# Moving the output projection, the weight splits and the first value projection to other steps of an attention loop

## The chip, the cores and the metric

The kernel runs on one core of one Trainium2 chip. The metric is the time of one execution on the device in microseconds (us), taken as the median of several runs. The core has five engines that run side by side and meet at semaphores: TensorE (PE, matmuls), VectorE (DVE), ScalarE (ACT), GpSimd (POOL) and SyncE (SP, which here issues nearly all DMAs).

## The reference, cut to what matters

One decoder layer over `x` of shape (4, 1024, 256): causal self-attention with rotary embedding, a cross-attention that gathers keys and values, and a feed-forward block with fake quantisation, each followed by a residual and a layer norm. The change touches the self-attention alone:

```python
q = (x @ wq.T + bq).reshape(Bx, Sx, H, DK).transpose(0, 2, 1, 3)   # 16 heads of 64
k = (x @ wk.T + bk).reshape(Bx, Sx, H, DK).transpose(0, 2, 1, 3)
v = (x @ wv.T + bv).reshape(Bx, Sx, H, DV).transpose(0, 2, 1, 3)
q, k = _rope(q, k)
scores = jnp.einsum('bhqd,bhkd->bhqk', q, k)
scores = jnp.where(causal[None, None], -jnp.inf, scores)
attn = jax.nn.softmax(scores / math.sqrt(DK), axis=-1)
out = jnp.einsum('bhqk,bhkd->bhqd', attn, v)
return out.transpose(0, 2, 1, 3).reshape(Bx, Sx, H * DV) @ wo.T + bo
x = _layernorm(x + attention(x))
```

## The kernel before

**Tiling.** A group `i` (16 of them, `GROUPS`) is four heads of one of the four batch entries; it is worked as two pairs of heads, n = 2i (p = 0) and n = 2i + 1 (p = 1), 32 pairs in all. A pair has 12 score units `s(n, u)` (128 keys by up to 512 queries, both heads), worked in six steps m = 0 to 5, two units each. In a step PE computes two score units and a small matmul that subtracts the row maximum (`scores` L492, `shift` L500); ACT takes the exponential into `probs` (`exponentials`, L649); POOL zeroes the triangle on the diagonal units (`mask_probs`, L913) and adds the probabilities up for the denominator (`add_probs`, L931 and L934); PE multiplies the probabilities of the step before with the values (`weigh`, L516).

**Work for other pairs, woven in.** Behind these in each step stand the uses of `step_uses(n, m)`:

- the row maxima of the next pair, in nine chunks c = 0 to 8 (`CHUNKS_AT` gives steps 1 to 4 three, two, two and two): PE computes a chunk (`max_chunk`, L459), ACT copies it to `chunks` (`copy_chunk`, L593), DVE masks it (L785) and reduces it (`maximum`, L791 and L796). DVE then forms `negmax` (`negate`, L803), PE turns it into rows (`max_row`, L471) at the end of the pair, and ACT copies them (`copy_row`, L584).
- in step 1 the denominators of the pair before: PE sums (`sums`, L528, kind "den"), ACT copies them to `drow`, which is `rden` (`spread_sums`, L663), and issues two DMAs; DVE inverts them in step 2 (`invert`, L808); SP spreads them by DMA over the partitions; DVE normalises in step 4 (`normalise`, L816).
- at most one full unit per step, by the table `FULL_AT`: `("qk", u)`, a quarter of the query and key projection of a later group (12 matmuls of 512 columns; ACT copies it, `stage`, L631; DVE rotates it, `rotate`, L734 and L738; POOL finishes it, `turn`, L950 and L951, after the next step's `add_probs`); `("v", u)`, half of the value projection of the next group (24 matmuls of 256 columns; ACT copies it, `values`, L638); `("out", u)`, half of the output projection of the group before (16 matmuls of 256 columns, L443; DVE adds it to `y`, `residual`, L826). For the first group other tables hold: `FIRST_FULL_AT` for n = 0, `FIRST_V_AT` for n = 1.

**PSUM.** Scores, chunks, maxima, projections, sums and outputs all share a ring of three slots (`SLOTS`) in the order that `slot_order` writes out. The k-th use waits until the (k-3)-th has been read: `s` by ACT's exponential, `max` by ACT's copy, `den` by ACT's copy, `out` by DVE's residual (`wait_slot`). In step 1 the order within the step is

```python
return ([full] if full else []) + chunks[:-1] + sums + chunks[-1:]
```

and in the other steps the chunks and then the full unit.

**Splits.** The weights of a group's projections (`qk` in two pieces, `v` in one) and the transposed inputs of a new batch entry (`x`, four pieces, for the groups 4, 8 and 12 only) come as fp32 pieces of 256 KB into three buffers `raw`. ACT rounds a piece to a high part (`high_x` L608, `high_qk` L615, `high_v` L622), DVE takes the rest as a low part (`low`, L743). In a step ACT does them between the exponentials and the copies of `step_uses`; DVE does them last in the step. `splits_at` says in which step. SP loads the pieces in the order of `splits_of`, and a load waits for the split of the piece three before it; SP works through one list, in which after three loads come the DMAs that put the rotated queries and keys into `operands` (`stack`, L322), the other loads, the output weights and the spreading of the inverses. The program for PE, ACT, DVE and POOL runs each engine in one fixed order through the same loops over n and m. The cross-attention and the feed-forward block follow when attention is done.

Of the kernel before, what the change touches and what calls it, by code (L numbers as in the profile page):

```python
# [20 lines left out]
NG = H // GH  # L21
GROUPS = B * NG
KT = E // P
# [11 lines left out]
STEPS = NU // 2  # L35
CHUNKS_AT = [range(0, 0), range(0, 3), range(3, 5), range(5, 7), range(7, 9), range(0, 0)]
LAST_CHUNKS = 4
# [1 line left out]
V_UNITS = 2  # L39
OUT_UNITS = 2  # L40
FULL_AT = [[("qk", 2), None, ("qk", 3), ("v", 0), None, ("v", 1)],
           [("out", 0), None, ("out", 1), ("qk", 0), None, ("qk", 1)]]
FIRST_FULL_AT = [("qk", 0), None, ("qk", 1), ("qk", 2), ("qk", 3), None]
FIRST_V_AT = [0, 2]
TERMS = 4
TURNS = 2
MBUF = 3
# [1 line left out]
X_PIECES = 2 * KT  # L49
# [27 lines left out]
def full_at(n, m):  # L77

    i, p = divmod(n, 2)
    if n == 0:  # L80
        return FIRST_FULL_AT[m] and ("qk", 1, FIRST_FULL_AT[m][1])
    if n == 1 and m in FIRST_V_AT:
        return "v", 1, FIRST_V_AT.index(m)
    if not FULL_AT[p][m]:
        return None
    kind, u = FULL_AT[p][m]
    group = i - 1 if kind == "out" else i + 1 + p
    return (kind, group, u) if 0 <= group < GROUPS else None


def turned_after(n, m):

    return full_at(n, m - 1) if m else full_at(n - 1, STEPS - 1) if n else None


def step_uses(n, m):

    full = full_at(n, m)
    chunks = [("max", n + 1, c) for c in CHUNKS_AT[m]] if n + 1 < PAIRS else []
    if m == 1:  # L100
        sums = [("den", n - 1, 0)] if n else []
        return ([full] if full else []) + chunks[:-1] + sums + chunks[-1:]
    return chunks + ([full] if full else [])
# [15 lines left out]
def split_order():  # L119

    order = [("x", 0, piece) for piece in range(X_PIECES)] + [("qk", 1, kt) for kt in range(KT)] + [("v", 1, 0)]
    for i in range(GROUPS - 2):
        order += splits_of(i)
    return order


def splits_of(i):

    weights = [("qk", i + 2, kt) for kt in range(KT)] + [("v", i + 2, 0)]
    if (i + 2) % NG:  # L130
        return weights
    x = [("x", (i + 2) // NG, piece) for piece in range(X_PIECES)]
    return x[:KT] + weights[:KT] + x[KT:] + weights[KT:]


def splits_at(n, m):

    i, p = divmod(n, 2)
    if n == 0 and m == STEPS - 1:
        return [("v", 1, 0)]  # L140
    if p == 0 or i + 2 >= GROUPS:
        return []
    pieces = splits_of(i)
    if len(pieces) == KT + 1:
        return {0: pieces[:KT], STEPS - 1: pieces[KT:]}.get(m, [])
    return {0: pieces[:KT], 1: pieces[KT:2 * KT], LAST_CHUNKS: pieces[2 * KT:3 * KT], STEPS - 1: pieces[3 * KT:]}.get(m, [])


def attention(nc, dram, y, psum):

    ctx = ExitStack()
    with ctx:
# [111 lines left out]
        pieces = {use: k for k, use in enumerate(split_order())}  # L264
# [35 lines left out]
        def _(sp):  # L300
# [54 lines left out]
            for i in range(GROUPS):  # L355
                n = 2 * i
                if i:
                    spread_inverses(n - 1)
                splits = splits_of(i) if i + 2 < GROUPS else []
                for kind, k, piece in splits[:RAW]:  # L360
                    load_piece(kind, k, piece)
                if i + 1 < GROUPS:
                    sp.wait_ge(s_rot, TURNS * QK_UNITS * (i + 2))
                    if i:
                        sp.wait_ge(s_s, NU * n)
                    stack(n + 2, ALL, s_ops[(n + 2) % OBUF])
                    sp.wait_ge(s_s, NU * (n + 1))
                    stack(n + 3, ALL, s_ops[(n + 3) % OBUF])
                for kind, k, piece in splits[RAW:]:
                    load_piece(kind, k, piece)  # L370
                if i:
                    sp.wait_ge(s_out, OUT_UNITS * i)
                    sp.dma_start(wo[:, :, :], dram["wo"][i % NG]).then_inc(s_wo, 16)
                spread_inverses(n)
# [203 lines left out]
        def _(act):  # L578
# [8 lines left out]
            def copy_chunk(n, c):  # L587

                k = NCH * n + c
                act.wait_ge(s_m, k + 1)  # L590
                if k >= MBUF:
                    act.wait_ge(s_mread, PARTS * (k + 1 - MBUF))
                nc.scalar.activation(chunks[k % MBUF][:, :, :], slot("max", n, c)[:, :, :], ACT.Copy, scale=-1.0)\  # L593
                  .then_inc(s_mcopy, 1)
# [15 lines left out]
            def high_qk(i, kt):  # L610

                k = pieces["qk", i, kt] - X_PIECES
                act.wait_ge(s_raw[k % RAW], 16 * (k // RAW + 1))
                act.wait_ge(s_qk_done, QK_UNITS * i)
                nc.scalar.activation(wqk_hi[:, kt, :], raw[k % RAW][:, :], ACT.Copy).then_inc(s_high, 1)  # L615
# [60 lines left out]
                high_x(0, piece)  # L676
            for kt in range(KT):
                high_qk(1, kt)
            for c in range(NCH):
                copy_chunk(0, c)  # L680
            copy_row(0)
            for n in range(PAIRS):
                i, p = divmod(n, 2)
# [30 lines left out]
        def _(dve):  # L714
# [26 lines left out]
            def low(src, hi, lo, k):  # L741
                dve.wait_ge(s_high, k + 1)
                V.tensor_tensor(lo, src, hi.bitcast(F32), ALU.subtract).then_inc(s_split, 1)  # L743
# [10 lines left out]
            def low_qk(i, kt):  # L754
                k = pieces["qk", i, kt]
                dve.wait_ge(s_qk_done, QK_UNITS * i)
                low(raw[(k - X_PIECES) % RAW][:, :], wqk_hi[:, kt, :], wqk_lo[:, kt, :], k)

            def low_v(i):
                k = pieces["v", i, 0]  # L760
                dve.wait_ge(s_v_done, V_UNITS * i)
                src = raw[(k - X_PIECES) % RAW][:, :].rearrange("p (k c) -> p k c", k=KT)
                low(src, wv_hi[:, :, :], wv_lo[:, :, :], k)
# [93 lines left out]
                low_x(0, piece)  # L857
            for kt in range(KT):
                low_qk(1, kt)
            dve.wait_ge(s_const, 16 * 3)  # L860
            dve.wait_ge(s_set, 7)
            spread_value_bias()
# [4 lines left out]
            for n in range(PAIRS):  # L867
                i, p = divmod(n, 2)
                for m in range(STEPS):
                    for kind, k, u in step_uses(n, m):  # L870
                        if kind == "max":
                            maximum(k, u)
                        elif kind == "out":
                            residual(k, u)
                    if m == 2 and n:
                        invert(n - 1)
                    if m == LAST_CHUNKS:
                        if n + 1 < PAIRS:
                            negate(n + 1)
                        if n:  # L880
                            normalise(n - 1)
                    if full_at(n, m) and full_at(n, m)[0] == "qk":
                        rotate(full_at(n, m)[1], full_at(n, m)[2])
                    for kind, k, piece in splits_at(n, m):
                        if kind == "x":
                            low_x(k, piece)
                        elif kind == "qk":
                            low_qk(k, piece)
                        else:
                            low_v(k)  # L890
                    if m == STEPS - 1:
                        if i % NG == 0:
                            add_bias(i // NG, p)
                        if p == 0 and i >= NG and i % NG == 1:
                            for half in range(2):
                                row_statistics(i // NG - 1, half)
                        if p == 0 and i >= NG and i % NG >= 2:
                            normalise_rows(i // NG - 1, i % NG - 2)
# [1559 lines left out]
```

## Time and profile before

| | |
|---|---|
| median of 3 runs | 2189.6 us (2189.22 to 2191.06) |
| the profiled execution | 2191.06 us, span 2189.3 us |
| attention, first operands to the last residual | about 0 to 1354 us of the span |
| the six-step loop | 64 to 1330 us |
| mean granted TensorE clock | 0.933 of full speed |

In the profile a row of a stretch or of the timeline gives busy microseconds; "[0.36 <-ACT ...]" behind a row is the time that the engine stood idle before it and what ended the wait. Times are from the start of the span. L numbers are lines of the kernel.

### The profile page before, as it was taken

The page shows a single profiled execution, that of the slowest core. Times are in us where ns is not written, and L with a number is a line of the kernel's source. Part 1 is how long each engine was busy: PE and PEld are TensorE (multiplying, and loading weights), DVE is VectorE, ACT ScalarE, POOL GpSimd, SP SyncE. Part 2 cuts the span into 40 slices and gives each one's busy share as a digit, 9 for nine tenths or more (in the row PEclk, how much of TensorE's full clock was granted, in tenths as well). Part 3 has the DMA queues.
Part 4 walks back from the last instruction along what each step waited for, and adds up shares of the span by engine and source line. Part 5 has one row for each costly group of instructions (what it writes and reads, how often), then busy time and mean ns, then how long its engine had stood idle before and what let it go on. Part 6 is the DMA issues. An engine that isn't in the chain of part 4 may idle for free. (4 is left out here: it accounts for less than half of the span.)

```text
span 2189.3 us, 42272 instructions
## 1 busy us (share of the span) xinstructions
PE 1856.8 (85%) x16902; PEld 1112.3 (51%) x16907; DVE 1614.4 (74%) x2216; ACT 1310.5 (60%) x1718; POOL 1419.1 (65%) x1067
## 2 busy tenths in 40 slices
PE   5889999999999999999999996587887788873675
PEld 2445545545545555545555544365665566653332
DVE  5867777777787787796786741669778778689676
ACT  2556656666565665665665651376856756783466
POOL 2677867976976887787787772354555455535346
PEclk8999999999999999999999997799988998996786
DMA  6123213203203212312221202000000000100002
GB/s 191 50 53 78 64 35 78 64 15 78 73 26 78 64 27 67 74 49 54 68 53 36 64 16 70 7 8 2 2 8 2 2 2 2 44 2 1 2 1 77
DMA packets 57507, 92.33 MB, mean 42 GB/s; under 512 B 25312, under 2 KB 35552, under 8 KB 53344
## 3 DMA queue, kind: packets, MB, share of 16 engines
q1 hardware_dynamic: 48096, 89.36, 15.8%
q8 instruction: 134, 2.20, 0.4%
q10 hardware_dynamic: 9216, 0.27, 0.2%
q14 instruction: 61, 0.50, 0.1%
HBM read 51.33 MB, written 4.46 MB: 25 GB/s over the span
## 5 line engine op out<-in xcount | busy, mean ns | idle before, releaser
L934 POOL TENSOR_TENSOR acc<-acc,probs 128x1024 f32<-128x1024 f32 (+3 forms) x320 | 583.5, 1823 | 100.0 <-ACT probs L649 69.6
L649 ACT ACTIVATE probs<-psum 128x1024 f32<-128x1024 f32 (+3 forms) x384 | 290.7, 812 | 154.6 <-PE psum L500 154.6
L593 ACT ACTIVATE chunks<-psum 128x1024 bf16<-128x1024 f32 x288 | 282.3, 1026 | 129.8 <-PE psum L459 84.0
L1492 ACT ACTIVATE onehot<-psum 128x1024 bf16<-128x1024 f32 x320 | 323.1, 1038 | 1.3 <-PE psum L1302 1.3
L791 DVE TENSOR_REDUCE lows<-chunks 128x2 f32<-128x1024 bf16 (+1 forms) x224 | 266.8, 1217 | 76.5 <-ACT chunks L593 66.6
L492 PE MATMUL psum<-operands 64*128 64x512 f32 (+3 forms) x1536 | 307.6, 512 | 16.2 <-ACT chunks L593 15.8
L1899 POOL TENSOR_TENSOR vs<-vs,wgt 128x1280 f32<-128x1280 f32 x64 | 156.3, 2442 | 248.2 <-DVE wgt L1743 248.1
L516 PE MATMUL psum<-probs,vals 128*64 128x512 f32 (+3 forms) x1536 | 294.3, 500 | 17.7 <-POOL probs L913 13.8
L1320 PE MATMUL psum<-pieces,onehot 128*128 128x64 bf16 x7680 | 287.7, 198 | 25.4 <-ACT vs L1499 18.2
L1320 PEld LDWEIGHTS psum<-pieces,onehot 128*128 128x128 bf16 x7680 | 259.5, 101 | 87.1 <-issue 44.5
L913 POOL TENSOR_SCALAR_AFFINE_SELECT probs<-probs 128x256 f32<-128x256 f32 x256 | 151.4, 608 | 96.3 <-ACT probs L649 96.2
L734 DVE SCALAR_TENSOR_TENSOR turned<-staged,bqk,rot 128x512 f32<-128x512 f32 x128 | 160.0, 1290 | 65.9 <-ACT staged L631 65.9
L1709 DVE TENSOR_TENSOR prod<-psum,xq 128x320 f32<-128x320 f32 x256 | 124.0, 488 | 107.2 <-PE psum L1320 102.0
L1302 PE MATMUL psum<-i0T,near 32*128 32x512 bf16 x640 | 130.9, 409 | 83.4 <-ACT onehot L1492 77.0
L1499 ACT ACTIVATE vs<-psum 128x320 f32<-128x320 f32 x256 | 115.0, 449 | 144.7 <-DVE prod L1709 144.0
L492 PEld LDWEIGHTS psum<-operands 64*128 64x128 f32 x1536 | 130.3, 187 | 135.8 <-issue 63.4
L785 DVE TENSOR_TENSOR chunks<-chunks,later 128x512 bf16<-128x512 bf16 (+1 forms) x160 | 130.0, 813 | 77.3 <-ACT chunks L593 77.3
L516 PEld LDWEIGHTS psum<-probs,vals 128*64 128x64 f32 x1536 | 93.2, 136 | 167.2 <-issue 154.1
L459 PE MATMUL psum<-operands 64*128 64x512 f32 (+3 forms) x768 | 121.6, 400 | 32.8 <-ACT chunks L593 14.4
L738 DVE SCALAR_TENSOR_TENSOR staged<-staged,bqk,rot 128x512 f32<-128x512 f32 x128 | 145.9, 1180 | 2.3
L631 ACT ACTIVATE staged<-psum 128x1024 f32<-128x1024 f32 x64 | 65.6, 1026 | 128.6 <-PE psum L406 106.8
L443 PE MATMUL psum<-wo,ctxT 128*128 128x256 f32 x512 | 121.7, 392 | 17.1 <-DVE ctxT L816 11.5
(228 smaller groups left out, 3358.5 us busy)
## 6 DMA issues: line engine op xcount, KB each, us to landing
operands<-turned SPq DMA_DIRECT2D x124, 256.0 KB, 5.1
rden<-inverse_rows SPq DMA_DIRECT2D x64, 256.0 KB, 3.9
raw<-in_wqk SPq DMA_DIRECT2D x30, 256.0 KB, 4.3
y<-in_x SPq DMA_DIRECT2D x1, 4096.0 KB, 17.1
wo<-in_wo SPq DMA_DIRECT2D x16, 256.0 KB, 2.6
out<-res SPq DMA_DIRECT2D x16, 256.0 KB, 2.1
raw<-in_wv SPq DMA_DIRECT2D x15, 256.0 KB, 4.5
raw<-in_xT SPq DMA_DIRECT2D x12, 256.0 KB, 4.0
```

The source lines that it names most:

```text
L492: nc.tensor.matmul(dst[:, hh, 0:width], ops[n % OBUF][rows, 1, kt * P:(kt + 1) * P].bitcast(F32), ops[n % OBUF][rows, 0, a:a + width].bitc ...
L516: last = nc.tensor.matmul(obank[rows, hf, a - hf * BANK:BANK], vals[i % 2][:, kt, 2 * p + hh, :], probs[u % PBUF][:, hh, 0:width], start=k ...
L593: nc.scalar.activation(chunks[k % MBUF][:, :, :], slot("max", n, c)[:, :, :], ACT.Copy, scale=-1.0)\
L649: nc.scalar.activation(probs[u % PBUF][:, :, 0:width], slot("s", n, u)[:, :, 0:width], ACT.Exp, scale=1.0 / D ** 0.5).then_inc(s_exp, 1)
L734: V.scalar_tensor_tensor(out=dst, in0=x, scalar=b, in1=table[:, tok], op0=ALU.add, op1=ALU.mult)\
L738: V.scalar_tensor_tensor(out=x, in0=x, scalar=b, in1=table[:, tok], op0=ALU.add, op1=ALU.mult)\
L791: V.tensor_reduce(lows[:, :, place_of[0]:place_of[-1] + 1:step], src[:, :, 0:len(parts) * width].rearrange("p h (k q) -> p h k q", q=width ...
L913: G.affine_select(block, block, [[0, 2], [1, P]], ALU.is_ge, 0.0, base=0, channel_multiplier=-1)\
L934: G.tensor_tensor(dst, dst, src, ALU.add).then_inc(s_acc, 1)
L1320: last = nc.tensor.matmul(out, onehot[:, n % 2, k, tok:tok + P], pieces[b % 2][p][:, h, :, :].rearrange("p (s c) d -> p s (c d)", s=2), st ...
L1492: A.activation(onehot[:, n % 2, k, :], bc[m % 2], ACT.Relu).then_inc(s_oh, 1)
L1899: G.tensor_tensor(v, v, w.broadcast_to([P, TT * NK * 2, HD]), ALU.mult).then_inc(s_wm, 1)
```

## The change

Four tables of the order of work are edited; no instruction is added or taken away in the whole kernel.

- In the second pair of each group the second half of the output projection moves from step 2 to step 1, where it stands ahead of the chunks and the sums.
- In the second pair of each group the splits move: the two `qk` pieces from step 0 to step 1 and the `v` piece from step 5 to step 2. For a new batch entry the first two `x` pieces stay in step 0, the `qk` pieces stay in step 1, the `v` piece moves from step 5 to step 2 and is loaded ahead of the last two `x` pieces, and these move from step 4 to steps 3 and 4.
- In the first pair the value projection of group 1 runs in steps 1 and 5 (before: steps 0 and 2 of pair n = 1).
- For that, ACT and DVE split the value weights of group 1 ahead of the loop, right after its `qk` weights (before: in step 5 of the first pair).

```diff
 FULL_AT = [[("qk", 2), None, ("qk", 3), ("v", 0), None, ("v", 1)],
-           [("out", 0), None, ("out", 1), ("qk", 0), None, ("qk", 1)]]
-FIRST_FULL_AT = [("qk", 0), None, ("qk", 1), ("qk", 2), ("qk", 3), None]
-FIRST_V_AT = [0, 2]
+           [("out", 0), ("out", 1), None, ("qk", 0), None, ("qk", 1)]]
+FIRST_FULL_AT = [("qk", 0), ("v", 0), ("qk", 1), ("qk", 2), ("qk", 3), ("v", 1)]
...
     if n == 0:
-        return FIRST_FULL_AT[m] and ("qk", 1, FIRST_FULL_AT[m][1])
-    if n == 1 and m in FIRST_V_AT:
-        return "v", 1, FIRST_V_AT.index(m)
+        kind, u = FIRST_FULL_AT[m]
+        return kind, 1, u
...
     x = [("x", (i + 2) // NG, piece) for piece in range(X_PIECES)]
-    return x[:KT] + weights[:KT] + x[KT:] + weights[KT:]
+    return x[:KT] + weights + x[KT:]
...
 def splits_at(n, m):
     i, p = divmod(n, 2)
-    if n == 0 and m == STEPS - 1:
-        return [("v", 1, 0)]
     if p == 0 or i + 2 >= GROUPS:
         return []
-    pieces = splits_of(i)
-    if len(pieces) == KT + 1:
-        return {0: pieces[:KT], STEPS - 1: pieces[KT:]}.get(m, [])
-    return {0: pieces[:KT], 1: pieces[KT:2 * KT], LAST_CHUNKS: pieces[2 * KT:3 * KT], STEPS - 1: pieces[3 * KT:]}.get(m, [])
+    x = [("x", (i + 2) // NG, piece) for piece in range(X_PIECES)] if (i + 2) % NG == 0 else []
+    return [x[:KT], [("qk", i + 2, kt) for kt in range(KT)], [("v", i + 2, 0)], x[KT:KT + 1], x[KT + 1:], []][m]
...
             for kt in range(KT):
                 high_qk(1, kt)
+            high_v(1)
...
             for kt in range(KT):
                 low_qk(1, kt)
+            low_v(1)
```

## Rows read from the trace of the kernel before

**Rows 1.** Busy time of the engines in the loop's stretch, with its columns.
```profile
core 0: us, PE busy (x) PEld busy (x) DVE busy (x) ACT busy (x) POOL busy (x), PEclk, DMA share, GB/s
64.00:1354.00 1290.00, 1211.00 (x7292) 655.61 (x7288) 950.18 (x998) 766.57 (x936) 982.00 (x767) 0.99 0.22 52
```

**Rows 2.** Steps 0, 1, 2 of pair 15, then step 2 of pair 30.
```profile
671.10:677.63 6.53, 6.53 (x40) 4.30 (x37) 2.37 (x4) 4.72 (x7) 5.91 (x9) 1.00 0.81 181
677.63:683.23 5.60, 5.60 (x40) 2.53 (x41) 3.87 (x6) 3.04 (x5) 4.09 (x5) 1.00 0.00 0
683.23:691.85 8.62, 7.85 (x47) 4.62 (x43) 6.26 (x8) 5.48 (x6) 3.39 (x2) 1.00 0.02 3
...
1272.86:1277.83 4.97, 4.20 (x30) 1.66 (x27) 3.87 (x5) 3.71 (x5) 2.49 (x3) 1.00 0.03 2
```

**Rows 3.** Timeline of PE, steps 0 to 2 of pair 15 (start, us, engine, line).
```profile
680.30 0.78 PE L459 MATMUL psum<-operands 64*128 64x128 f32 x6
681.02 1.94 PE L528 MATMUL psum<-acc,ones 128*64 128x512 f32 x8
...
687.28 0.51 PE L459 MATMUL psum<-operands 64*128 64x512 f32 x2 [0.36 <-ACT probs L649]
688.20 1.99 PE L443 MATMUL psum<-wo,ctxT 128*128 128x256 f32 x8 [0.41 <-ACT probs L649]
```

**Rows 4.** Timeline of DVE and of POOL, pair 15.
```profile
677.79 1.22 DVE L826 TENSOR_TENSOR y<-y,psum 128x1024 f32<-128x1024 f32 x1 [4.33 <-issue]
...
681.96 0.43 DVE L785 TENSOR_TENSOR chunks<-chunks,later 128x512 bf16<-128x512 bf16 x1 [1.53 <-ACT chunks L593]
...
689.09 2.01 DVE L785 TENSOR_TENSOR chunks<-chunks,later 128x512 bf16<-128x512 bf16 x1 [1.00 <-ACT chunks L593]
...
688.47 2.35 POOL L934 TENSOR_TENSOR acc<-acc,probs 128x1024 f32<-128x1024 f32 x1
```

**Rows 5.** Timeline of ACT, pair 15: exponentials, chunk copies, the high part of v.
```profile
686.21 1.94 ACT L649 ACTIVATE probs<-psum 128x1024 f32<-128x1024 f32 x2
688.02 1.96 ACT L593 ACTIVATE chunks<-psum 128x1024 bf16<-128x1024 f32 x2
...
706.73 0.65 ACT L622 ACTIVATE wv_high<-raw 128x512 fp32r<-128x512 f32 x1
```

**Rows 6.** Timeline of PE, step 3 of pair 30: both score units.
```profile
1277.83 2.04 PE L492 MATMUL psum<-operands 64*128 64x512 f32 x8 [0.41 <-ACT probs L649]
```

**Rows 7.** Step 1 of pair 5 (ACT, PE) and of pair 13 (PE).
```profile
281.25 0.63 ACT L615 ACTIVATE wqk_high<-raw 128x512 fp32r<-128x512 f32 x1 [3.28 <-DMA raw<-in_wqk]
...
282.85 0.67 PE L459 MATMUL psum<-operands 64*128 64x256 f32 x4 [2.01 <-ACT chunks L593]
...
283.76 3.29 PE L492 MATMUL psum<-operands 64*128 64x512 f32 x8 [0.24 <-ACT chunks L593]
...
602.90 0.51 PE L459 MATMUL psum<-operands 64*128 64x256 f32 x4 [1.09 <-ACT chunks L593]
603.82 2.04 PE L492 MATMUL psum<-operands 64*128 64x512 f32 x8 [0.41 <-ACT chunks L593]
```

**Rows 8.** Timeline of DVE and PE in pairs 0 and 1.
```profile
74.99 0.95 DVE L785 TENSOR_TENSOR chunks<-chunks,later 128x512 bf16<-128x512 bf16 x1
...
102.20 1.06 PE L471 MATMUL psum<-ident,negmax 128*64 128x128 bf16 x16 [3.35 <-DVE negmax L803]
...
108.31 0.39 PE L427 MATMUL psum<-wv_high,xT_high 128*128 128x256 f32 x1 [1.03 <-DVE wv_low L743]
...
111.37 0.92 PE L492 MATMUL psum<-operands 64*128 64x256 f32 x8
...
118.80 1.02 PE L459 MATMUL psum<-operands 64*128 64x128 f32 x6 [4.52 <-DMA operands<-turned]
```

**Rows 9.** Timeline of POOL, pair 31.
```profile
1313.22 4.88 POOL L934 TENSOR_TENSOR acc<-acc,probs 128x1024 f32<-128x1024 f32 x2 [2.59 <-ACT probs L649]
```

**Rows 10.** The first pair of group 5, as a stretch.
```profile
470.30:509.80 39.50, 37.52 (x244) 20.89 (x240) 38.34 (x38) 24.73 (x30) 36.41 (x27) 1.00 0.24 58
```

## The prediction

> **What bounds the kernel now.** I read the engines' busy time by stretch first, then one pair of heads cut into its six steps, then the timelines of PE, ACT, DVE and POOL over the same steps, and last the places where PE stands idle longest. In the loop PE is busy 1211.0 of 1290 us [rows 1], at a granted clock of 0.99, the level of 2.4 GHz. So the loop is a stream of matmuls with some 79 us of holes. The change adds no matmul and removes none. It can move the time only through those holes: those it fills, and those it makes. The places are few. In steps 0 and 1 of pair 15 PE is busy all the time (6.53 of 6.53 and 5.60 of 5.60 us); step 2 has 8.62 us with 7.85 busy [rows 2]. Its 0.77 us of hole are two waits for ACT's exponentials, 0.36 us ahead of the second chunk and 0.41 us ahead of the output projection [rows 3].
>
> **1. The output projection moves from step 2 to step 1 (15 groups).** Pair 30 has no full unit in step 2, and that step takes 4.97 us with the same 0.77 us of hole [rows 2]. So the unit itself is 8.62 - 4.97 = 3.65 us of PE, and leaving step 2 gives back these 3.65 us and no hole. In step 1, which has no hole to fill, they are paid again. Moving alone is zero.
>
> What is not zero is the ring. In step 1 the order becomes s, s, out, max 0, max 1, den, max 2. The sums are the third use behind the projection, so PE may not start them until DVE has added the projection to `y`. DVE takes 1.22 us for that and began it 0.16 us after PE's next matmul in the same group's step 0 (677.79, against 677.63 where step 1 begins) [rows 2, 4]. So the sums can start 1.38 us after max 0, for which I put 1.44 us with the semaphore; between max 0 and the sums lie only 681.02 - 680.30 = 0.72 us of work today [rows 3]. The new hole is 1.44 - 0.72 = **0.72 us**, in pairs 3 to 29, 14 times: **+10.1 us**. Bounds: 0, if something already holds the sums back, and 1.4 us, if the two chunks slip too. DVE is free there (it had been idle for 4.33 us before the same operation one step earlier [rows 4]), so I take 0.72. Behind the residual on DVE are queued the chunks 0 to 2; their copies come no earlier, so nobody waits. The other new ring neighbours cost nothing: the second half now waits for the residual of the first, done at 679.01, and is due at 680.30 [rows 3, 4]. SP waits for the projection before it loads the next output weights; that comes earlier, ahead of an inversion that it waits for anyway. In pair 31 there are no chunks, and the sums stand right behind the projection, with a score unit as third neighbour: no hole. There, though, POOL works to the end as the last in line. It loses a pause of 2.59 us ahead of units 6 and 7 [rows 9] but gets units 4 and 5 3.65 us later: **+1.1 us**.
>
> **2. The v split moves from step 5 to step 2 (14 groups).** ACT does it between the exponentials and the copies of chunks 3 and 4. In pair 15 ACT has no pause there: exponentials from 686.21, copies from 688.02 [rows 5]. The high part takes 0.65 us [rows 5], so the copy of chunk 3, of 0.98 us, ends at about 689.6 instead of 689.0. Without the projection in step 2, the next use on PE is the pair of score units of step 3, the first at 688.20 (it needs the second exponential, as the projection did), the second 1.02 us later at 689.2 (half of 2.04 us [rows 6]); and this one needs chunk 3 copied. In pair 30, the same order without a split, it just fits: no further hole [rows 6]. With the split it is late by 0.4 to 0.65 us; I take **0.55**, 14 times: **+7.7 us**. Before, the projection lay in between and would have covered it; that cover is what part 1 takes away. In step 5, where the split leaves, ACT had time, so nothing is gained there.
>
> DVE does the low parts at the end of steps 1 and 2, two for `qk`, one for `v`. It is busy 3.87 of 5.60 and 6.26 of 8.62 us in these steps [rows 2], and the chunks of step 3 come a full unit later than those of step 2, so I cost the low parts at nothing. If that cover is gone, see the second rival. `qk` on ACT in step 1 lies behind the exponentials while PE works on the projection: nothing.
>
> **3. New batch entries (pairs 5, 13, 21).** Here one `qk` piece is loaded late; ACT waits 3.28 us for it before it copies chunk 0, and PE then stands for 2.01 + 0.24 us in pair 5 and 1.09 + 0.41 us in pair 13 [rows 7]. After the hole in pair 5 the score units take 3.29 us for what takes 2.04 at full clock [rows 6, 7]; so that hole costs 2.25 + 1.25 = 3.5 us. Now 3.65 us of projection stand ahead of chunk 0, more than either hole, while the load is released as before (by the first `x` piece's split in step 0). All of it goes: 3.5 + 1.5 + 1.5 = **-6.5 us**. The last two `x` pieces no longer stand together ahead of step 4's copies, where they put up to one high part (0.65 us [rows 5]) on the copies' way: I take -0.4 us each time, **-1.2 us**; bounds 0 and -2. The `v` load is now released by the second `x` piece, the last two `x` loads by the `qk` low parts at the end of step 1, a step or more ahead of their use.
>
> **4. The first pairs.** Ahead of the loop ACT and DVE each get one more piece on the way to the first chunk: between 0.65 and 1.3 us, I take **+1.1**. In pair 0 the first half of v stands ahead of the chunks. DVE began on the first chunk at 74.99 without a pause [rows 8]; the projection (111.37 - 108.31 = 3.06 us [rows 8]) and ACT's copy of it push that by 1.75 us at least, and DVE is the one that PE waits for at the end of pair 0 (3.35 us on `negmax` [rows 8]): **+1.75**. The second half of v lies in that hole, free. In pair 1 the wait for `operands` (4.52 us [rows 8]) hangs on DVE and POOL, so what v leaves in step 0 is turned into a longer wait, but the 3.06 us that leave step 2 are won. The low part of v is no longer beside POOL's last `turn`, some -0.7. Together 1.1 + 1.75 - 0.7 - 3.06 = **-0.9 us**, bounds -5 (the chain to `operands` not later at all, no clock lost after the wait) and +3.
>
> **5. The first pair of group 1, 5, 9, 13** has DVE busy 38.34 of 39.50 us [rows 10]; the low part that left the step before gives it a start: **-1 us** in all, bounds 0 and the 1.98 us of hole per pair, -8 [rows 10].
>
> **A rule weighed against the low parts.** When DVE masks a chunk while POOL adds probabilities, the mask takes 2.01 us instead of 0.43 us, 1.58 us more, beside a POOL addition of 2.35 us [rows 4]. If each of the three low parts that move into these steps met an addition so, DVE would lose some 4.7 us per group; in steps 0 to 2 it has 6.53 + 5.60 + 8.62 - (2.37 + 3.87 + 6.26) = 8.25 us free [rows 2], so the sum stays as it is, and this is the second rival. The Trainium skill (SBUF — State Buffer, Who interferes with whom) says that a VectorE instruction with two SBUF inputs contends with a GpSimd instruction that reads SBUF, and that whichever comes second blocks until the first is done; by it each low part could wait for a whole addition, 7.05 us per group, still under 8.25. With the held mask the trace agrees.
>
> **Sum:** the cross-attention and the feed-forward block are untouched. 10.1 + 1.1 + 7.7 - 6.5 - 1.2 - 0.9 - 1 = **+9.3 us** on the profiled execution, 2191.06 us (a span of 2189.3 and 1.8 around it): 2200.4. The median of before is 1.5 us below that execution, so I predict 2198.9, rounded **2199 us**.
>
> **Rivals.**
>
> (a) *Faster: DVE relieved ahead of the first pairs.* In such pairs DVE is nearly full and PE has 1.98 us of hole per pair, 39.50 - 37.52 [rows 10]. If these holes come from DVE starting late because of the low part of v at the end of the step before, all 14 shrink. It decides from 9.3 / 14 = 0.7 us per pair; at 1.5 us per pair the gain is 21 instead of 1, and the time 2179 us. For it speaks how full DVE is; against it that the low part came last in step 5, and that ordinary pairs wait for exponentials which depend on ACT. Chance 0.1.
>
> (b) *Slower still: the low parts held by POOL's additions.* Three low parts, each held for up to 2.35 us, behind which chunks 3 and 4, the inversion, chunks 5 and 6, the rotation and `negate` stand queued on DVE; `max_row` and then all of PE wait for `negate`. At 1 us per group, 14 groups: 2213 us. Against it: the 8.25 us that DVE has free. Chance 0.15.
>
> (c) *No change.* Only one of the two new holes opens: for instance ACT catches up while PE waits for the residual, so that chunk 3 is in time. Without the 7.7 us: 2191 us; without the 10.1 us: 2189 us. It would also be so if the change just traded one for the other. Against it: the copy of the sums, its two DMA issues and chunk 2 lie between the residual and the exponentials and hang on the sums, so ACT gains nothing. Chance 0.2.
>
> **How the numbers follow.** My forecast has 0.55, (a) 0.1, (b) 0.15, (c) 0.2. What a measurement can tell from no change is about 0.2%, 4.4 us. The forecast's own range is 2194 to 2205: the two holes at 0.3 and 1.0 us on either side, and the bounds of part 4. The range for 8 in 10 leaves out (a) and the far end of (b): 2187 to 2212. Slower: 0.55 + 0.15 = 0.70; same: 0.20; faster: 0.10.
>
> **What would show it.** In ordinary second pairs, step 1 of 5.60 + 3.65 + 0.72 = 10.0 us with the sums waiting for DVE's `y` (L826); step 2 of 5.0 us; a wait of about 0.5 us of the second score unit of step 3 for ACT's copy of chunks (L593). In pairs 5, 13 and 21 no hole ahead of chunk 2. In pair 1 a longer wait for `operands`. I am wrong if the sums do not wait for L826, if `negmax` is what PE waits for at the end of second pairs, or if first pairs get shorter by more than 0.3 us.

## The result, and the profile after

The changed kernel takes 2227.3 us (median of 4 runs, 2224.2 to 2232.0) against 2189.6 us: the ratio is 1.0161 [1.0142, 1.0180], 37.7 us slower by these medians and 35 us by the ratio. The forecast was 2199 us, with a range of 2187 to 2212: the direction was right, the size was not. The profiled execution took 2223.39 us, 32.3 us more than that of before. Three slow executions are left out of all numbers: 2312.2 us of the changed kernel, at a granted clock of 0.81, 2292.0 us of the kernel before, and 6400.7 us of an experiment below. Over the other 15 executions on record of the changed kernel the median is 2224.3 us. PE's busy time in the loop is unchanged, 1211.4 us (64 to 1382 us of the span) against 1211.0 [rows 1], so all of it is holes.

The steps 0 to 5 of pair 15, as stretches; the first three answer to [rows 2]:

```profile
688.10:694.63 6.53, 6.53 (x40) 4.31 (x36) 2.46 (x3) 3.72 (x5) 5.11 (x7) 1.00 0.67 149
694.63:704.69 10.06, 9.32 (x55) 5.54 (x56) 4.36 (x7) 4.04 (x7) 3.40 (x5) 1.00 0.10 27
704.69:709.65 4.96, 4.23 (x30) 1.70 (x26) 2.92 (x4) 3.70 (x5) 0.87 (x1) 1.00 0.04 5
709.65:718.04 8.39, 8.05 (x36) 3.76 (x36) 8.25 (x9) 6.21 (x7) 7.07 (x4) 1.00 0.00 0
718.04:722.57 4.53, 4.53 (x25) 1.86 (x26) 4.53 (x5) 3.24 (x4) 1.55 (x4) 1.00 0.43 113
722.57:731.26 8.69, 6.43 (x50) 3.75 (x46) 8.62 (x7) 3.73 (x5) 7.62 (x5) 1.00 0.02 3
```

Before, steps 3 to 5 of this pair took

```profile
691.85:699.67 7.82, 7.82 (x38) 3.85 (x37) 5.22 (x7) 3.88 (x4) 4.34 (x2) 1.00 0.33 90
699.67:704.20 4.53, 4.53 (x27) 1.86 (x27) 3.38 (x5) 3.28 (x5) 1.65 (x4) 1.00 0.08 21
704.20:711.02 6.82, 6.37 (x51) 3.75 (x48) 4.53 (x4) 3.65 (x6) 6.39 (x4) 1.00 0.00 1
```

Steps 1 and 2 are as forecast: 10.06 and 4.96 us (forecast 10.0 and 5.0). Step 3 is 0.57 us longer (forecast 0.55), of which the timeline of PE shows 0.30 us as a wait. The surprise is step 5: 8.69 us instead of 6.82 here and 8.65 to 8.69 in every ordinary second pair up to 27, and DVE is busy in all of steps 3, 4 and 5. The three waits on the timeline of PE:

```profile
702.52 1.94 PE L522 MATMUL psum<-acc,ones 128*64 128x512 f32 x8 [0.74 <-DVE y L821]
...
711.12 1.13 PE L486 MATMUL psum<-operands 64*128 64x512 f32 x4 [0.30 <-ACT chunks L587]
...
730.74 0.64 PE L465 MATMUL psum<-ident,negmax 128*64 128x128 bf16 x16 [1.81 <-DVE negmax L798]
```

DVE in steps 3 to 5, and POOL beside it. L738 is the low part, L729 and L733 the rotation, L798 `negmax`:

```profile
717.53 1.53 DVE L738 TENSOR_TENSOR wv_low<-raw,wv_high 128x512 fp32r<-128x512 f32 x1
...
721.24 1.72 DVE L729 SCALAR_TENSOR_TENSOR turned<-staged,bqk,rot 128x512 f32<-128x512 f32 x2
723.00 5.02 DVE L733 SCALAR_TENSOR_TENSOR staged<-staged,bqk,rot 128x512 f32<-128x512 f32 x2
...
730.31 0.38 DVE L798 TENSOR_TENSOR negmax<-lows 128x16 bf16<-128x16 f32 x1
```

```profile
722.39 2.79 POOL L930 TENSOR_TENSOR acc<-acc,probs 128x1024 f32<-128x1024 f32 x1
725.63 1.84 POOL L930 TENSOR_TENSOR acc<-acc,probs 128x768 f32<-128x768 f32 x1 [0.45 <-POOL acc L930]
```

Before, the same operations of this pair (L738 was the rotation there) were

```profile
702.28 1.56 DVE L738 SCALAR_TENSOR_TENSOR staged<-staged,bqk,rot 128x512 f32<-128x512 f32 x2
```

```profile
704.08 2.35 POOL L934 TENSOR_TENSOR acc<-acc,probs 128x1024 f32<-128x1024 f32 x1
```

The last two operations of the rotation, 1.56 us together before, take 5.02 us. Before, they ended ahead of POOL's addition of unit 8; now they begin at 723.00, just behind its start at 722.39. Line numbers shift with the edits; the names of the tiles tell which operation a row is.

By pairs, counted from the first score matmul of one to that of the next: the 11 ordinary second pairs from pair 3 on are 32.9 us longer, pairs 5, 13 and 21 are 3.6 us longer, the first pairs 2 to 30 are 6.8 us shorter, pairs 0 and 1 are 1.9 us longer, the loop begins 2.6 us later, and from pair 31 to the last residual it is 0.3 us more. That makes the attention 34.5 us longer. The stage behind it, which no edit touches, happened to be 2.2 us shorter (833.7 us against 835.8), which leaves the 32.3 us. That stage took 830.0 to 841.0 us in the 16 profiled executions of this study, so a few us between whole executions say nothing of an edit in the loop; the counts by pairs are the finer measure.

### The profile page after: what moved, and what is told of

It is laid out like the page before. It is cut to its first block and busy times, and to the rows that moved or that the text cites. A ratio compares the mean times of both kernels' runs of the same rounds, so it can differ in the third digit from the quotient of the medians.

```text
span 2221.6 us, 42277 instructions
## 1 busy us (share of the span) xinstructions
PE 1860.2 (84%) x16907; PEld 1111.1 (50%) x16907; DVE 1673.1 (75%) x2216; ACT 1311.9 (59%) x1718; POOL 1416.4 (64%) x1067
## 5 line engine op out<-in xcount | busy, mean ns | idle before, releaser
L930 POOL TENSOR_TENSOR acc<-acc,probs 128x1024 f32<-128x1024 f32 (+3 forms) x320 | 593.8, 1856 | 54.3 <-ACT probs L643 24.8
L486 PE MATMUL psum<-operands 64*128 64x512 f32 (+3 forms) x1536 | 310.2, 512 | 24.8 <-ACT chunks L587 18.1
L729 DVE SCALAR_TENSOR_TENSOR turned<-staged,bqk,rot 128x512 f32<-128x512 f32 x128 | 176.7, 1419 | 45.1 <-ACT staged L625 45.1
L733 DVE SCALAR_TENSOR_TENSOR staged<-staged,bqk,rot 128x512 f32<-128x512 f32 x128 | 193.8, 1553 | 2.3
L927 POOL COPY acc<-probs 128x1024 f32<-128x1024 f32 x64 | 68.6, 1071 | 153.2 <-ACT probs L643 153.2
L821 DVE TENSOR_TENSOR y<-y,psum 128x1024 f32<-128x1024 f32 x32 | 39.1, 1221 | 165.1 <-issue 86.8
L780 DVE TENSOR_TENSOR chunks<-chunks,later 128x512 bf16<-128x512 bf16 (+1 forms) x160 | 116.9, 730 | 56.6 <-ACT chunks L587 56.6
L453 PE MATMUL psum<-operands 64*128 64x512 f32 (+3 forms) x768 | 124.4, 403 | 31.9 <-ACT chunks L587 12.2
```

The costliest lines, as they stand in the source:

```text
L486: nc.tensor.matmul(dst[:, hh, 0:width], ops[n % OBUF][rows, 1, kt * P:(kt + 1) * P].bitcast(F32), ops[n % OBUF][rows, 0, a:a + width].bitc ...
L729: V.scalar_tensor_tensor(out=dst, in0=x, scalar=b, in1=table[:, tok], op0=ALU.add, op1=ALU.mult)\
L733: V.scalar_tensor_tensor(out=x, in0=x, scalar=b, in1=table[:, tok], op0=ALU.add, op1=ALU.mult)\
L930: G.tensor_tensor(dst, dst, src, ALU.add).then_inc(s_acc, 1)
```

## The experiments

Each run is compared with runs of the kernel before on the same chip, whose medians were 2189.1 to 2191.3 us.

### The three parts alone

Only the projection's move:

```diff
-           [("out", 0), None, ("out", 1), ("qk", 0), None, ("qk", 1)]]
+           [("out", 0), ("out", 1), None, ("qk", 0), None, ("qk", 1)]]
```

> The kernel before with one edit: the second half of the output projection in step 1 instead of step 2. Theory L (the hole of 1.81 us ahead of max_row in second pairs comes from the low parts on DVE, which moved into steps 1 and 2 beside POOL's additions): no such hole here; step 1 is 10.0 us with the sums waiting 0.74 us for DVE's y, 14 times +10.4, the holes of pairs 5, 13 and 21 are filled, -6.5; 2193 to 2195 us. Rival S (step 2 shorter by 3.65 us alone presses DVE's chunks, rotation and negate together): the hole of 1.8 us is there, 14 times +26 on top; about 2220 us. The second score unit of step 3 should wait for nothing, as no split stands ahead of the copy of chunk 3.

2196.9 us, 1.0035 [1.0016, 1.0054]. Second pairs are 40.8 us (pair 15: steps 10.06, 4.96, 7.87, 4.53, 6.82). No hole ahead of `max_row`; Rival S by itself is out. What nobody expected is that the first pairs grow by 4.5 us together, all of it in their step 0. PE's waits for POOL's masks in that step went from 0.6 to 3.5 us (in the whole loop 33 times, 17.5 us in all; before 19 times, 13.8 us). PE's waits, in total us, times, longest:

```profile
PE psum L516 <- POOL probs L913: 17.5, 33, 3.2
...
PE psum L528 <- DVE y L826: 10.8, 14, 1.1
PE psum L471 <- DVE negmax L803: 5.0, 3, 3.3
```

Only the splits, with the projection left in step 2:

```diff
-    return x[:KT] + weights[:KT] + x[KT:] + weights[KT:]
+    return x[:KT] + weights + x[KT:]
...
+    return [x[:KT], [("qk", i + 2, kt) for kt in range(KT)], [("v", i + 2, 0)], x[KT:KT + 1], x[KT + 1:], []][m]
```

> The kernel before with the splits of splits_of and splits_at moved as in the change, the projection left in step 2, the first pairs as before. Theory L in its plain form (the low parts alone make DVE late): negmax late by 1.8 us in second pairs, 2189.6 + 26 = 2215 us. Rival S, or that both moves are needed: the 3.65 us of projection in step 2 cover the low parts and ACT's high part of v, no hole in steps 3 and 5: 2188 to 2192 us.

2191.7 us, 1.0012 [0.9998, 1.0026]; ordinary second pairs 39.9 us as before. So theory L in its plain form falls too. On DVE the low parts are held here as well, but the rotation is not:

```profile
687.60 3.62 DVE L741 TENSOR_TENSOR wqk_low<-raw,wqk_high 128x512 fp32r<-128x512 f32 x2
...
695.60 2.12 DVE L741 TENSOR_TENSOR wv_low<-raw,wv_high 128x512 fp32r<-128x512 f32 x1
...
701.87 1.56 DVE L736 SCALAR_TENSOR_TENSOR staged<-staged,bqk,rot 128x512 f32<-128x512 f32 x2
```

The 3.65 us of projection in step 2 give DVE the time.

Only the first pairs (`FIRST_FULL_AT`, `high_v(1)` and `low_v(1)` ahead of the loop, as in the diff above):

> The kernel before with only the first pairs changed: v of group 1 in steps 1 and 5 of pair 0, its high and low part ahead of the loop. In the changed kernel the loop began 2.6 us later and pair 2 began 4.5 us later than before, of which 0.55 and 1.83 us are the holes of pair 1's steps 3 and 5. Theory (the three parts are independent): +2.1 us, 2191.7 us. Rival (the first pairs hide what happens ahead of the loop): within 0.5 us of before.

2192.0 us, 1.0003 [0.9990, 1.0016]: nothing that can be told from no change, and the same holds for the splits alone. In its profiled execution the loop begins at 66.5 us. Over all kernels run it began at 61.6 to 64.0 us without this edit and at 64.5 to 67.2 with it; pairs 0 and 1 took 86.5 us here and 86.6 before.

Alone the three parts add 7.7, 2.5 and 2.8 us to the median, 13 together; all at once they add 37.7. By the traces, from the start of the loop to the last residual, they add 10.1, 0.4 and 0.9 us alone and 32.0 at once. So 20 to 25 us lie between the parts.

### Which split, and how

The two `qk` low parts first in step 1, where DVE idles:

```diff
+                    if m == 1:
+                        for kind, k, piece in splits_at(n, m):
+                            low_qk(k, piece)
                     for kind, k, u in step_uses(n, m):
```

> The changed kernel with one edit: in step 1 DVE does the two low parts of qk first, ahead of the residual and the chunks, where it stood idle for 5.1 us and POOL is at rest; all else, ACT's high parts too, as in the change. Theory L with the collision (the low parts took 3.62 us beside an addition of POOL, against 1.50 us before, and pushed the rotation into the next additions, 5.02 us against 1.56): the low parts take about 1.5 us, the rotation about 1.6 to 2.5, the hole ahead of max_row goes; 2227 - 26 = 2201 us. Rival S (the order of chunks, rotation and negate behind a short step 2 is enough): hole still over 1 us, 2215 us or more. Both expect the 0.74 us wait of the sums and the wait in step 3 to stay.

2226.5 us, 1.0176 [1.0155, 1.0197]: no effect, against my expectation. DVE gets a pause ahead of chunk 3 and loses it again to held masks; the low part of v is as long and the rotation as late:

```profile
716.77 1.54 DVE L738 TENSOR_TENSOR wv_low<-raw,wv_high 128x512 fp32r<-128x512 f32 x1
...
722.28 4.99 DVE L733 SCALAR_TENSOR_TENSOR staged<-staged,bqk,rot 128x512 f32<-128x512 f32 x2
```

From this came a new theory, C: between the inversion and chunk 5 the low part of v has no slack in front of it; it sends the rotation across the start of POOL's addition. Four runs followed. The split of v back in step 5:

```diff
-    return x[:KT] + weights + x[KT:]
+    return x[:KT] + weights[:KT] + x[KT:] + weights[KT:]
...
-    return [..., [("v", i + 2, 0)], x[KT:KT + 1], x[KT + 1:], []][m]
+    return [..., [], x[KT:KT + 1], x[KT + 1:], [("v", i + 2, 0)]][m]
```

> The changed kernel with one edit: the split of v back in step 5 (and loaded last), on ACT and DVE. New theory C: DVE's low part of v, between the inversion and chunk 5, delays the rotation of step 3 by 1.5 us, just past the start of POOL's addition of unit 8; the last two operations of the rotation then wait for POOL's additions (5.0 us instead of 1.6), and negmax is late. C expects: the rotation's last two operations under 2 us, no hole ahead of max_row, no wait in step 3; 43.1 us of an ordinary second pair become 40.8, 2227 - 14 x 2.35 = 2194 us. Rival W (it is the amount of DVE's work in steps 1 to 4, the two low parts of qk count as much): half of the hole stays, 2205 us or more.

2202.7 us, 1.0058 [1.0038, 1.0077]; ordinary second pairs 40.8 us, no hole ahead of `max_row`, no wait in step 3. The rotation's last two operations took

```profile
706.68 1.59 DVE L733 SCALAR_TENSOR_TENSOR staged<-staged,bqk,rot 128x512 f32<-128x512 f32 x2
```

The mechanism is as C has it; the total is 9 us over the expected 2194. The first pairs account for it: they are 5.3 us longer than before, where the changed kernel had them 6.8 us shorter.

The split of `qk` back in step 0:

```diff
+    w = [("qk", i + 2, kt) for kt in range(KT)]
+    return [x[:KT] if x else w, w if x else [], [("v", i + 2, 0)], x[KT:KT + 1], x[KT + 1:], []][m]
```

> The changed kernel with one edit: the split of qk back in step 0 for ordinary groups. Theory C: nothing changes by more than 3 us, the hole of 1.81 us ahead of max_row stays, 2224 to 2229 us, since the rotation is delayed by the low part of v alone. Rival W: the two low parts of qk leave DVE's crowded steps, the hole falls by at least 1 us, 2213 us or less.

2225.3 us, 1.0162 [1.0125, 1.0199]: step 5 stays at 8.7 us. W, the mere amount of DVE's work, is out.

Only DVE's low part of v later, at the end of step 3, behind the rotation:

```diff
+                    late = splits_at(n, 2) if m == 3 else []
+                    for kind, k, piece in late + (splits_at(n, m) if m != 2 else []):
```

> The changed kernel with one edit: DVE does the low part of v at the end of step 3, behind the rotation, ACT's high part stays in step 2. Theory C: the rotation starts 1.5 us earlier and ahead of POOL's addition, no or nearly no hole ahead of max_row, the wait for ACT's copy in step 3 (0.55 us) stays: 2227 - 25 = 2202 us. Rival W: the same work is on DVE ahead of negmax, so the hole stays: 2220 us or more.

2211.8 us (the median of three executions, 2209.4 to 2217.3), 1.0107 [1.005, 1.0164], slower than expected by 10 us. In ordinary second pairs the hole is gone (41.3 us, steps 3 and 5 of 8.4 and 6.82), as C has it; in pairs 5, 13 and 21, where a low part of x follows, 1.6 us of hole remain; and the first pairs, 6.8 us shorter in the changed kernel, are 4.4 us longer than before here.

The direct trial of C: nothing is moved or taken away, POOL gets one wait more.

```diff
+                    if m == 4 and p == 1 and i + 2 < GROUPS:
+                        pool.wait_ge(s_term, TERMS * (QK_UNITS * (i + 2) + 1))
                     for u in (2 * m, 2 * m + 1):
                         add_probs(n, u)
```

> The changed kernel with one wait more and nothing else: in second pairs POOL does not add unit 8 before DVE has finished the rotation of step 3. Theory C (who comes first at the addition decides): the rotation's last two operations take about 1.6 us instead of 5.0, the hole ahead of max_row goes, though a wait was added: 2227 - 25 = 2202 us. Rival W, or any theory in which POOL's additions do not hold DVE up: the same hole or more, 2227 us or above.

2243.7 us, 1.024 [1.020, 1.028]. DVE and POOL in pair 15, and PE at the end of it:

```profile
730.85 1.41 DVE L733 SCALAR_TENSOR_TENSOR staged<-staged,bqk,rot 128x512 f32<-128x512 f32 x2
...
734.55 0.27 DVE L798 TENSOR_TENSOR negmax<-lows 128x16 bf16<-128x16 f32 x1
```

```profile
732.34 2.38 POOL L930 TENSOR_TENSOR acc<-acc,probs 128x1024 f32<-128x1024 f32 x1 [2.08 <-DVE staged L733]
```

```profile
736.71 0.64 PE L465 MATMUL psum<-ident,negmax 128*64 128x128 bf16 x16
...
741.44 0.65 PE L510 MATMUL psum<-probs,vals 128*64 128x256 f32 x4 [2.02 <-POOL probs L909]
```

This settles the mechanism: with the same work in the same order on DVE, and only POOL kept off, the rotation's end takes 1.41 us instead of 5.02 and PE does not wait for `negmax`. The time of the kernel I had wrong: POOL has no 2 us to give. It now masks units 10 and 11 late, and PE waits for that in the next pair, 2.0 us here; the first pairs are 37.7 us longer than before. The collision is paid by one of the two.

And the smallest pair of edits that makes it, the projection in step 1 and, in ordinary groups, v in step 2:

```diff
-        return {0: pieces[:KT], STEPS - 1: pieces[KT:]}.get(m, [])
+        return {0: pieces[:KT], 2: pieces[KT:]}.get(m, [])
```

> The kernel before with two edits: the second half of the output projection in step 1 of every second pair, and the split of v in step 2 of the ordinary second pairs. Theory C: these two alone make the rotation collide; second pairs 43.1 us with 1.8 us ahead of max_row, first pairs behind them about 0.8 us shorter than with the projection alone, since POOL catches up in the hole: 2196.9 + 11 x 2.35 - 11 x 0.8 + 2 = 2216 us. Rival: the moved qk splits are needed too: no hole ahead of max_row, at most the wait in step 3, 2203 us.

2220.7 us, 1.0139 [1.0118, 1.0159]. The ordinary second pairs are 43.2 us, and the rotation again took

```profile
717.51 5.01 DVE L738 SCALAR_TENSOR_TENSOR staged<-staged,bqk,rot 128x512 f32<-128x512 f32 x2
```

The moved `qk` splits, the load order and the first pairs are not needed for it.

### The two small waits

The projection behind chunk 0 in step 1, in the kernel before with the projection moved:

```diff
+        if full and full[0] == "out":
+            return chunks[:1] + [full] + chunks[1:-1] + sums + chunks[-1:]
```

> The kernel before with two edits: the second half of the output projection in step 1, and there behind chunk 0 instead of ahead of it, so that in the ring the sums follow the copy of chunk 0 and not DVE's residual. Theory R (the 0.74 us wait of the sums comes from the ring neighbour alone): no wait of the sums, ordinary second pairs 40.0 us as before, the holes of pairs 5, 13, 21 filled; with the first pairs 0.3 us longer each, as in the run with the projection alone: 2189 - 6 + 4 = 2187 us, about 10 under that run. Rival: the sums wait for something else, for instance the copy of chunk 0, and the time is that of the run with the projection alone, 2196 us.

2191.5 us, 1.0015 [0.9997, 1.0032]. Step 1 of pair 15 is 9.44 us instead of 10.06, and the sums (L530 here) follow without a hole:

```profile
680.46 0.49 PE L461 MATMUL psum<-operands 64*128 64x512 f32 x2
680.88 1.94 PE L530 MATMUL psum<-acc,ones 128*64 128x512 f32 x8
```

So the wait was the ring neighbour's. Against the run with the projection alone the second pairs from 3 on are 8.9 us shorter together; of the 10 us that 14 x 0.74 us makes, the medians show 5 us. The same edit in the changed kernel:

> The changed kernel with the projection of step 1 behind chunk 0. Theory R with C: the sums do not wait, -10 us; chunks 3 to 8 and the low part of v stand as before the edit against POOL's additions, so the hole ahead of max_row stays: 2217 us. Rival: freed of the wait, DVE and POOL meet otherwise and the hole of step 5 goes too, 2200 us or less.

2216.9 us, 1.0127 [1.0105, 1.0148]: 10 us less by the medians, with step 5 still at 8.7 us. By the pairs it is 8.3 us less in the second pairs from 3 on, and the first pairs are 3.0 us longer than in the changed kernel, so that the medians meet 14 x 0.74 us is in part luck.

ACT's high part of v behind the copies of chunks 3 and 4, DVE's low part at the end of step 3:

```diff
+                    if m == 2 and splits_at(n, m):
+                        high_v(i + 2)
                     if m == 3:
                         copy_out(n, 0)
```

> The changed kernel with two edits to the split of v: ACT's high part in step 2 behind the copies of chunks 3 and 4 instead of ahead, DVE's low part at the end of step 3. Theory: the wait of the second score unit of step 3 (0.55 us in 14 pairs) is ACT's 0.65 us ahead of the copy of chunk 3; it goes, and the hole of step 5 is gone in ordinary pairs, as in the run with the low part alone in step 3 (2214.6): 2207 us. Rival: the wait in step 3 comes from the copy being late anyway, the time stays at 2214 us.

2209.2 us, 1.0082 [1.0062, 1.0103]. That is 3 us under the run with the low part alone moved, and the intervals overlap; what shows the effect is the trace. The second pairs from 3 on are 6.4 us shorter than in that run, and the second score unit of step 3 no longer waits for ACT's copy. Both units now stand in one row; the 0.42 us ahead of it, a wait for the exponentials, was there in the changed kernel too.

```profile
699.93 2.04 PE L486 MATMUL psum<-operands 64*128 64x512 f32 x8 [0.42 <-ACT probs L643]
```

### A version under both

The gain in the change was the filled holes of pairs 5, 13 and 21. Taken alone, with the order of the run behind chunk 0 and the split of v in step 4:

```diff
+    if p and (i + 2) % NG == 0 and i + 2 < GROUPS and m in (1, 2):
+        return ("out", i - 1, 1) if m == 1 and i else None
...
-        return {0: pieces[:KT], STEPS - 1: pieces[KT:]}.get(m, [])
+        return {0: pieces[:KT], LAST_CHUNKS: pieces[KT:]}.get(m, [])
```

> A candidate for a version under both: the kernel before, with the second half of the output projection in step 1 (behind chunk 0) only in the three second pairs that split a new batch entry, and the split of v in step 4 instead of step 5 in the others. Theory: the three holes of together 6 us ahead of chunk 2 are filled, ordinary pairs keep their length, and the first pairs of groups 1, 5, 9, 13 lose 0.5 us each, as in the run with the splits alone: 2182 us. Rival: the split of v in step 4 puts DVE's low part beside POOL's additions and makes negmax late, 2190 us or more.

2184.0 us, 0.9984 [0.9966, 1.0002]. The three pairs are 6.2 us shorter together, but the first pairs 4.5 us longer, and the interval holds 1. So once more with the split of v left in step 5:

> The kernel before with the second half of the output projection in step 1, behind chunk 0, in the three second pairs that split a new batch entry, and nothing else. Theory: those three pairs are 6.2 us shorter together, as in the run with the v split in step 4, and the first pairs do not grow by their 4.5 us, as that growth came from the v split in step 4: 2182 us, faster than the kernel before. Rival: the first pairs grow from the projection's place, 2184 us as there.

2184.1 us, 0.9966 [0.9950, 0.9982]: faster than the kernel before by 0.34%, though the interval overlaps the last one's. Pair 13 (the first row; the second is the kernel before) is 40.40 us, against 41.90. The first pairs grow by 1.1 us, so most of their 4.5 us came from the split of v in step 4:

```profile
585.10:625.50 40.40, 38.95 (x229) 20.97 (x224) 28.79 (x33) 26.13 (x35) 25.93 (x22) 1.00 0.28 73
```

```profile
590.00:631.90 41.90, 38.99 (x228) 20.93 (x226) 28.05 (x34) 25.86 (x35) 25.74 (x21) 1.00 0.27 70
```

## Why the prediction was right or wrong

**Part 1, the projection.** Right in mechanism and size: a wait of the sums for DVE's residual, 0.74 us (forecast 0.72), 14 times; it went when the ring order was changed. For pair 31 I forecast +1.1: its last sums, which wait for POOL, start 35.8 us after the pair instead of 34.8, so this came as forecast; but the last residual came only 0.3 us later, as what lies between, from the inversion to the residual, was shorter.

**Part 2, ACT's high part of v.** Right: step 3 is longer by 0.57 us (forecast 0.55), and both the wait and the length went with the operation's place.

**Part 2, DVE's low parts.** This is the step that failed: "I cost the low parts at nothing". I counted DVE's free time in steps 0 to 2 and had 8.25 us; but most of that lies ahead of the copy of chunk 2, where nothing is ready to be done. What counts is the stretch from there to `negate`, and in it the projection's move had just taken 3.65 us away. There the low part of v costs 1.5 us and moves the start of the rotation by as much, which then falls behind POOL's addition and takes 3.5 us more. I had also said that the chunks of step 3 come a full unit later than those of step 2, which is the cover that part 1 takes away; I saw this for ACT and left it to a rival for DVE. The hole is 1.8 us in each of the 14 pairs (and 0.45 us more in the three with x pieces).

**The second rival** was the right one and had 0.15. It named the wait (`negmax`) and the cause (operations held by POOL's additions), but it priced it at 1 us per group where 1.8 were measured, and it put the hold on the low parts. These are held too (the two of `qk` take 3.62 us), in the kernel with the splits alone as well, where it costs nothing. The hold that decides is on the rotation, which the change does not touch.

**Part 3, new batches.** Right for the holes: all three are gone. The pairs are longer by 3.6 us in all, for they carry the three new holes. The -1.2 us for the last two `x` pieces did not come: in the runs with the splits alone and with v back in step 5, step 5 of pair 13 took 6.82 us against 7.00 before, 0.2 us where I had 0.4, and in the changed kernel the hole ahead of `max_row` is 0.45 us longer in these pairs, where a low part of x stands in step 3.

**Part 4, the first pairs of all.** The loop began 2.6 us later, where I had +1.1. Pair 0 took 2.7 us more (forecast 1.75). Pair 1 took 0.8 us less; without the 0.6 and 1.8 us of part 2 that is 3.2 us less, where I had 3.8. The wait for `operands` was not longer but shorter, 3.52 us, with a new hole of 4.09 us ahead of the value matmuls before it. Together +2.0 us instead of -0.9. By itself this part gave no change that can be measured.

**Part 5.** I had -1 us for the four first pairs of groups 1, 5, 9 and 13. With the splits alone they were 1.8 us shorter together, in the changed kernel 3.0 us. But all the first pairs together were 6.8 us shorter in the changed kernel, and 3.0, 4.4 and 5.3 us longer than before in the three versions whose ordinary pairs have no hole ahead of `max_row` and in which POOL was not made to wait. From this I estimate that a hole of 1.8 us ahead of a first pair gives back some 0.9 us in it ((6.8 + 5.3) / 14), and costs about 1 us net. I had looked at DVE alone here; POOL counts as well.

**The signs.** Of the three signs of being wrong that I named, two came: PE waits for `negmax` at the end of second pairs, and the first pairs are shorter by 0.45 us on average.

**The sum.** With the hole of step 5 and POOL's part, the terms hold: 14 x (0.74 + 0.57 + 1.84) = 44.1, the holes of new batches -6.5 and +1.4, the first pairs -6.8, the start and the rest of pairs 0 and 1 +2.0, the end of the attention +0.3: 34.5, as measured in the attention. The median of 15 executions lies 34.7 us above that of before; that of the four lies 37.7 us above. Not settled is why the first pairs grow by some 4 us with the projection alone in step 1; that PE waits longer there for POOL's masks is shown, what delays POOL was not tried.

## What to carry to other kernels

An engine's idle time in a stretch is no cover for work that is moved there unless the idle time lies behind the point from which its inputs are ready; count from that point to the next deadline. When a unit that filled time for all engines leaves a step, look again at everything else that is put there: the parts of this change cost 13 us apart and 37.7 us together. And where VectorE operations with two SBUF inputs run beside GpSimd additions, as here, follow who starts first at each pair of operations; 1.5 us of shift turned 1.6 us of work into 5.0.

## What the runs showed of the hardware

Two VectorE operations with two SBUF inputs each took 1.41 to 1.78 us together when they began ahead of POOL's addition (1.78 us in the run with the projection alone), and 4.99 to 5.02 us when they began just behind a GpSimd addition of 128 x 1024, and each was held: one by the addition of unit 8, the next by that of unit 9. POOL's addition of unit 8 grew from 2.35 to 2.79 us; it began while VectorE's operation ahead of these two was still running, and it took 2.79 us too in the run with the projection alone, where the rotation's last operation ran across its start. The Trainium skill (SBUF — State Buffer, Who interferes with whom) states that the later of two such operations blocks until the first is done, and that issue order decides; the trace agrees, and the run in which POOL was made to wait shows it from the other side. That the hold chains, since the held operation ends only as the next addition begins, is what I had not expected.
